# Interleaving the next pair's first graph product with the two tiles' attention products on TensorE

## The chip, the cores and the metric

The kernel runs on one core of a Trainium2 chip. The metric is the device time of one launch in microseconds (us); less is better. Five engines work side by side, each with its own instruction queue: TensorE (PE: matrix products and transposes), VectorE (DVE), ScalarE (ACT), GpSimd (POOL) and SyncE (SP, which only issues transfers here).

## The reference, cut to what matters

A graph layer over N = 3327 nodes with 256 features (padded here to 26 tiles of 128 rows). It runs two steps, each of which adds three products to the residual:

```python
S = S + eye(n)
Rf = S / clip(S.sum(axis=1, keepdims=True), 1e-12)
Rb = S / clip(S.sum(axis=0), 1e-12)[:, None]
Xf, Xb, Xa = X, X, X
for s in range(2):
    logits = (Xa @ W1) @ W2 @ (Xa @ W3).T
    # per row: keep the largest softmax entries up to a mass of 0.9, softmax over them
    A = top_p_softmax(logits, 0.9)
    Xf = Rf @ Xf;  Xb = Rb @ Xb;  Xa = A @ Xa
    Z = Z + Xf @ U1[s] + Xb @ U2[s] + Xa @ U3[s]
out = x + layernorm(X + Z) * gamma + beta
```

`S` is the adjacency input. `X` is the layer norm of the input `x`, cut off below at zero.

## The kernel before

The 26 row tiles are taken as 13 pairs (`TILES = 2`, `GROUPS = 13`). All engines run the same list of slots, once for each of the two steps. Slot g does three stages at once, for three neighbouring pairs:

- **end**, pair g-1: `attend(a)` on TensorE for tile a = 0, 1. It transposes the kept weights in `e` (through `tr`, copied by ScalarE to `pt`) and multiplies them by the features into `ax`. Then the projections `op` by U1, U2, U3. ScalarE copies `op` to `part` (step 0, L664) or `fin` (step 1, L667) and raises `op_copied`. VectorE's `finish()` waits for it.
- **solve**, pair g: VectorE finds each row's threshold (`probe`, `bracket`, `collect`, `window`, `threshold`) and `keep()` writes the kept weights into `e` and raises `kept_ready`, for both tiles at once in step 0 (L1179), tile by tile in step 1 (L1187).
- **begin**, pair g+1: `logits(a, k)` on TensorE, issued piece by piece inside `attend(a)`, copied to `e` by ScalarE (L634); VectorE's `row_max(a)` (L820) over them; ScalarE's exponentials (L680) and early probes (L698). And the graph product `sg`: 26 products of the adjacency slabs with the features (L541) and one with the identity (L545, L549) for each tile.

Each product on fp32 operands stands in the trace as two MATMUL records, so a tile's 26 products are 52 records. In step 0 a graph product has 257 columns (Xf and Xb are the same there, and a column of ones gives the row sums), in step 1 it has 512.

TensorE's queue in a slot is: attend(0) with the logits of the next pair's tile 0, attend(1) with those of tile 1, the projections of both tiles, the graph product of tile 0, the graph product of tile 1. VectorE's queue in a slot is: the last early probe and the further probes, `bracket`, `collect(0)`, `row_max(0)`, `collect(1)`, `row_max(1)`, `finish()`, `window`, `threshold`, `keep`. Slot g's attend(0) waits for `kept_ready`, which VectorE raises at the end of slot g-1. So the two queues meet twice in each slot: VectorE waits for `op_copied` in `finish()`, and TensorE waits for `kept_ready` at the next slot's first transpose.

The adjacency of one tile comes in four parts (`PARTS = 4`) through two buffers `slab`; the load of a part waits until the part two before it is used. SyncE issues these loads in one queue with the stores of `xs` and `part` (step 0) and the loads of `part` and `xres` (step 1). ScalarE copies the graph product of pair g, scaled, from `sg` to `gr` (L619) in slot g, during attend(1); TensorE's next graph product into the same bank waits for that (`gr_ready`).

Slot -1 and slot 0 have no attend: TensorE does logits and graph products only. Slots 12 and 13 have no begin.

Of the kernel before, what the change touches and what calls it, by code (L numbers as in the profile page):

```python
# [35 lines left out]
D = 256  # L36
DH = D // P
DA = 64
TILES = 2
GROUPS = NT // TILES  # L40
PARTS = 4
# [37 lines left out]
def gnn_program(nc, x, adjt, w1, w2d, w3d, u1, u2, u3, gamma, beta, ident_in, out):  # L79
# [6 lines left out]
    with ExitStack() as ctx:  # L86
# [214 lines left out]
        def _(sp):  # L301
# [8 lines left out]
            for step in range(2):  # L310

                if step:
                    sp.wait_ge(pt_used, entries_before(1, 0))
                sp.dma_start(u12[:, :, 0:D], u1[step].rearrange("(c p) n -> p c n", p=P)).then_inc(u_loaded, 16)
                sp.dma_start(u12[:, :, D:2 * D], u2[step].rearrange("(c p) n -> p c n", p=P)).then_inc(u_loaded, 16)
                sp.dma_start(u3s[:, :, :], u3[step].rearrange("(c p) n -> p c n", p=P)).then_inc(u_loaded, 16)
                if step:

                    sp.wait_ge(ratio_ready, 1)  # L320
                    for a in range(TILES):
                        sp.wait_ge(xs_stored[a], 16 * GROUPS)
                        sp.wait_ge(part_stored[a], 16 * GROUPS)
                    sp.dma_start(xa[:, :, :], xa_dram.rearrange("t p d -> p t d")).then_inc(xa_loaded, 16)

                for i, (c, n) in enumerate(PREP):
                    sp.wait_ge(prep_lo, NC * step + i + 1)
                    k = n // P
                    sp.dma_start(q_hi[c // P:c // P + k].rearrange("t p n -> p t n"),
                                 q_hs[:, i % 2, 0:n].bitcast(F32).rearrange("p (t n) -> p t n", n=P)).then_inc(q_stored[i % 2], 16)  # L330
                    sp.dma_start(q_lo[c // P:c // P + k].rearrange("t p n -> p t n"),
                                 q_ls[:, i % 2, 0:n].bitcast(F32).rearrange("p (t n) -> p t n", n=P)).then_inc(q_stored[i % 2], 16)
                wait_queries_stored(sp, step)

                def slot(g, par, end, solve, begin, step=step):
                    def load_slab(a, p):

                        n = PARTS * per_tile(step, g + 1, a) + p
                        wait(sp, slab_used, n - 1)
                        j, blocks = SLAB[p]  # L340
                        sp.dma_start(slab[p % 2][:, 0:blocks, :],
                                     adjt[bass.ds(TILES * (g + 1) + a, 1), :, j:j + blocks].rearrange("t p b n -> p (t b) n")
                                     ).then_inc(slab_loaded[p % 2], 16)

                    if begin:
                        for a in range(TILES):
                            t = TILES * (g + 1) + a

                            wait(sp, lg_done, NC * (per_tile(step, g + 1, a) - TILES + 1))
                            sp.dma_start(qh[a][:, :].bitcast(F32), q_hi[bass.ds(t, 1)].rearrange("t p n -> p (t n)")).then_inc(q_loaded[a], 16)  # L350
                            sp.dma_start(ql[a][:, :].bitcast(F32), q_lo[bass.ds(t, 1)].rearrange("t p n -> p (t n)")).then_inc(q_loaded[a], 16)
                        load_slab(0, 0)
                        load_slab(0, 1)
                    if step and end and (not isinstance(g, int) or g >= 2):
                        store_out(g - 2)
                    if end:
                        for a in range(TILES):
                            t = TILES * (g - 1) + a
                            if step == 0:
                                sp.wait_ge(xs_ready, per_tile(step, g - 1, a) + 1)  # L360
                                sp.dma_start(xa_dram[bass.ds(t, 1)].rearrange("t p d -> p (t d)"), xs[a][:, :]).then_inc(xs_stored[a], 16)
                            else:

                                wait(sp, y_ready, TILES * (g - 1) + a - TILES + 1)
                                sp.dma_start(part[a][:, :], part_dram[bass.ds(t, 1)].rearrange("t p d -> p (t d)")).then_inc(part_loaded[a], 16)
                                wait(sp, y_done, TILES * (g - 1) + a - TILES + 1)
                                sp.dma_start(xres[a], x3[bass.ds(t, 1)].rearrange("t p d -> p (t d)")).then_inc(part_loaded[a], 16)
                    if begin:
                        for a in range(TILES):
                            for p in range(PARTS):  # L370
                                if a or p >= 2:
                                    load_slab(a, p)
                    if end:
                        for a in range(TILES):
                            t = TILES * (g - 1) + a
                            if step == 0:
                                sp.wait_ge(part_ready, per_tile(step, g - 1, a) + 1)
                                sp.dma_start(part_dram[bass.ds(t, 1)].rearrange("t p d -> p (t d)"), part[a][:, :]).then_inc(part_stored[a], 16)
                    if step and end and not begin and not solve:
                        store_out(GROUPS - 1)  # L380

                def store_out(pair):
                    for a in range(TILES):
                        t = TILES * pair + a
                        sp.wait_ge(y_done, t + 1)
                        sp.dma_start(out[bass.ds(t, 1)].rearrange("t p d -> p (t d)"), y[a]).then_inc(out_stored[a], 16)

                slots(slot, sp)
# [5 lines left out]
        def _(pe):  # L394
            pe.wait_ge(loaded, 7 * 16)
            for step in range(2):
# [41 lines left out]
                def slot(g, par, end, solve, begin, step=step):  # L438
# [31 lines left out]
                    def logits(a, k):  # L470
# [6 lines left out]
                        pe.matmul(lg[i][:, 0:n], qh[a][:, :], kt[:, c:c + n], start=True, stop=False)  # L477
                        pe.matmul(lg[i][:, 0:n], ql[a][:, :], kt[:, c:c + n], start=False, stop=True).then_inc(lg_done, 1)  # L478

                    for a in range(TILES):  # L480
                        if end:
                            attend(a)
                        elif begin:
                            for k in range(NC):
                                logits(a, k)
                    if end:

                        base = entries_before(step, g - 1) + TILES * PASSES
# [36 lines left out]
                                                         start=False, stop=d == DH - 1)  # L525
                                last.then_inc(pt_used, 1)
                    if begin:

                        for a in range(TILES):

                            wait(pe, gr_ready, per_tile(step, g + 1, a) - TILES + 1)
                            for p, (first, blocks) in enumerate(SLAB):
                                pe.wait_ge(slab_loaded[p % 2], 16 * (PARTS // 2 * per_tile(step, g + 1, a) + p // 2 + 1))
                                for b in range(blocks):
                                    j = first + b
                                    if step:
                                        rhs = feat[:, j, 0:2 * D + 2].rearrange("p (c d) -> p c d", c=2)[:, :, 0:D]
                                        dst = sg[a][:, :].rearrange("p (c d) -> p c d", c=2)
                                    else:
                                        rhs, dst = feat[:, j, 0:D + 1], sg[a][:, 0:D + 1]  # L540
                                    last = pe.matmul(dst, slab[p % 2][:, b, :], rhs, start=j == 0, stop=False)  # L541
                                last.then_inc(slab_used, 1)
                            if step == 0:
                                own = feat[:, bass.ds(TILES * (g + 1) + a, 1), 0:D + 1].rearrange("p t d -> p (t d)")
                                pe.matmul(sg[a][:, 0:D + 1], ident[:, :], own, start=False, stop=True).then_inc(sg_added, 1)  # L545
                            else:
                                own = feat[:, bass.ds(TILES * (g + 1) + a, 1), 0:2 * D + 2].rearrange(
                                    "p t (c d) -> p (t c) d", c=2)[:, :, 0:D]
                                pe.matmul(sg[a][:, :].rearrange("p (c d) -> p c d", c=2), ident[:, :], own,  # L549
                                          start=False, stop=True).then_inc(sg_added, 1)  # L550

                slots(slot, pe)

# [2 lines left out]
        def _(act):  # L556
# [9 lines left out]
            for step in range(2):  # L566
# [36 lines left out]
                def slot(g, par, end, solve, begin, step=step):  # L603
# [32 lines left out]
                    for a in range(TILES):  # L636
                        if end:
                            base = entries_before(step, g - 1)
                            for k in range(PASSES):
                                copy_bank(base + a * PASSES + k, (a * PASSES + k) % 2, min(BLOCKS, NT - k * BLOCKS))  # L640
                                if begin and k >= 1:
                                    copy_logits(a, k - 1)
                                if solve and a == 1 and 1 <= k <= halves * TILES:
                                    graph((k - 1) // halves, (k - 1) % halves)

                            act.wait_ge(pt_used, ax_done(step, g - 1, a))
# [647 lines left out]
```

## Time and profile before

| | before |
|---|---|
| median of 3 runs | 2630.84 us (2630.23 to 2631.69) |
| the profiled execution's own time | 2630.55 us |
| its span in the trace | 2628.9 us |
| TensorE matmul busy | 2112.5 us, 80% |
| VectorE busy | 2048.6 us, 78% |
| ScalarE busy | 1248.7 us, 47% |

Busy time is an average over all stages. Two engines stand near 80% of the span, so neither is the bound throughout by this table alone; which of them waits for the other is read from the waits in single slots. 1.65 us of the execution lie outside the span.

### The profile page before, as it was taken

All of it is one profiled execution on the core that took longest, in us unless ns stands there. A gap on an engine that the chain in (4) does not pass through costs nothing.

```text
span 2628.9 us, 31611 instructions
## 1 busy us (share of the span) xinstructions
PE 2112.5 (80%) x8594; PEld 1488.5 (57%) x8594; DVE 2048.6 (78%) x5675; ACT 1248.7 (47%) x1710; POOL 127.1 (5%) x171
## 2 busy tenths in 40 slices
PE   2759995989999989146898999595999999999555
PEld 1447774777777777033346646363565566566244
DVE  1388888778888877851688888888898889889883
ACT  3445553555555555014355665353655655655321
POOL 1010000000000000000000000000000000000001
PEclk9989997999999999568999999797999999999877
DMA  5443441554444433003220221111112211211100
GB/s 123 118 118 88 109 109 58 121 120 92 112 111 107 111 91 83 10 2 106 82 79 14 60 58 41 47 33 40 49 38 58 58 40 46 72 42 37 33 17 21
DMA packets 94434, 181.01 MB, mean 69 GB/s; under 512 B 8832, under 2 KB 54336, under 8 KB 94272
## 3 DMA queue, kind: packets, MB, share of 16 engines
q1 hardware_dynamic: 86784, 135.07, 17.7%
q0 software_dynamic: 7488, 44.31, 8.8%
q14 instruction: 124, 1.02, 0.1%
q8 instruction: 38, 0.62, 0.1%
HBM read 158.89 MB, written 20.45 MB: 68 GB/s over the span
## 4 chain that ended last, share of the span: by engine, by line
DVE 37%; PE 37%; issue 10%; DVEq 6%; ACT 5%; DMA 4%; SPq 0%; ACTq 0%; POOL 0%; POOLq 0%
PE ax L464 15%; PE sg L541 9%; DVE w L866 6%; DVE e L1161 5%; DVE found L1014 5%; DVE w L1010 3%; PE tr L444 3%; DVE negmax L820 3%; DMA slab<-in_adjt 3%; DVEq L805 2%; PE op L513 2%; PE lg L477 2%; PE lg L478 2%; ACT pt L607 1%; DVEq L1012 1%
## 5 line engine op out<-in xcount | busy, mean ns | idle before, releaser
L541 PE MATMUL sg<-feat,slab 128*128 128x257 f32 (+1 forms) x2704 | 898.3, 489 | 41.3 <-DMA slab<-in_adjt 41.2
L541 PEld LDWEIGHTS sg<-feat,slab 128*128 128x128 f32 x2704 | 508.5, 190 | 416.7 <-issue 320.4
L698 ACT ACTIVATE junk<-e,minus_t 128x3327 bf16<-128x3327 f32 x144 | 442.4, 3072 | 236.8 <-DVE minus_t L859 150.3
L444 PE MATMUL tr<-ident,e 128*128 128x128 f32 x1352 | 206.5, 280 | 271.4 <-DVEq L1179 155.5
L634 ACT ACTIVATE e<-lg 128x512 f32<-128x512 f32 (+1 forms) x364 | 204.0, 566 | 445.8 <-PE lg L478 445.2
L607 ACT ACTIVATE pt<-tr 128x512 f32<-128x512 f32 (+1 forms) x442 | 238.2, 556 | 292.2 <-PE tr L444 292.0
L464 PE MATMUL ax<-xa,pt 128*128 128x256 f32 x1352 | 337.4, 393 | 49.2 <-ACT pt L607 49.2
L444 PEld LDWEIGHTS tr<-ident,e 128*128 128x128 f32 x1352 | 171.1, 145 | 318.4 <-DVEq L1179 123.7
L464 PE MATMUL ax<-feat,pt 128*128 128x256 f32 x1352 | 328.9, 385 | 6.9 <-ACT pt L607 6.9
L866 DVE SCALAR_TENSOR_TENSOR w<-e,tx 128x3327 f32<-128x3327 f32 x84 | 309.5, 3684 | 7.6 <-issue 0.6
L464 PEld LDWEIGHTS ax<-xa,pt 128*128 128x128 f32 x1352 | 253.7, 197 | 86.7 <-ACT pt L607 36.1
L464 PEld LDWEIGHTS ax<-feat,pt 128*128 128x128 f32 x1352 | 247.1, 192 | 42.8 <-ACT pt L607 8.9
L1014 DVE MAX8 found<-w 128x8 f32<-128x416 f32 (+1 forms) x512 | 258.8, 579 | 4.7
L1010 DVE SCALAR_TENSOR_TENSOR w<-e,small 128x3327 f32<-128x3327 f32 x64 | 235.6, 3681 | 3.7 <-issue 0.4
L477 PE MATMUL lg<-kt,qh 128*128 128x512 f32 (+1 forms) x364 | 203.5, 559 | 22.6 <-DMA ql<-q_lo 16.7
L820 DVE TENSOR_REDUCE negmax<-e 128x1 f32<-128x3327 f32 x52 | 188.2, 3619 | 29.7 <-ACT e L634 26.0
L1161 DVE SCALAR_TENSOR_TENSOR e<-e,small 128x3327 f32<-128x3327 f32 x52 | 189.5, 3682 | 1.9
L680 ACT ACTIVATE e<-e,negmax 128x3327 f32<-128x3327 f32 x52 | 159.6, 3070 | 1.7
L478 PE MATMUL lg<-kt,ql 128*128 128x512 f32 (+1 forms) x364 | 140.2, 385 | 0.0
L1171 DVE TENSOR_TENSOR e<-e,w 128x3327 f32<-128x3327 f32 x28 | 101.5, 3625 | 2.1
L477 PEld LDWEIGHTS lg<-kt,qh 128*128 128x128 f32 x364 | 70.9, 195 | 48.0 <-ACT e L634 19.7
L741 POOL TENSOR_TENSOR fin<-fin,gb 128x256 f32<-128x256 f32 x26 | 19.5, 749 | 1517.5 <-DVE fin L1219 1517.5
(248 smaller groups left out, 1859.7 us busy)
## 6 DMA issues: line engine op xcount, KB each, us to landing
slab<-in_adjt SPq DMA_DIRECT2D x104, 448.0 KB, 3.4
xa<-in_adjt POOLq DMA_DIRECT2D x52, 832.0 KB, 8.6
slab<-in_adjt SPq DMA_DIRECT2D x104, 384.0 KB, 3.2
part_dram<-part SPq DMA_DIRECT2D x26, 256.0 KB, 4.0
part<-part_dram SPq DMA_DIRECT2D x26, 256.0 KB, 3.0
xa<-in_x SPq DMA_DIRECT2D x1, 3328.0 KB, 15.5
qh<-q_hi SPq DMA_DIRECT2D x52, 64.0 KB, 2.7
ql<-q_lo SPq DMA_DIRECT2D x52, 64.0 KB, 2.9
```

The costliest lines, as they stand in the source:

```text
L444: last = pe.transpose(tr[i][:, b * P:(b + 1) * P], s, ident[:, :])
L464: last = pe.matmul(ax[:, a * D:(a + 1) * D], pt[i][:, b * P:(b + 1) * P], values, start=j == 0, stop=j == NT - 1)
L477: pe.matmul(lg[i][:, 0:n], qh[a][:, :], kt[:, c:c + n], start=True, stop=False)
L541: last = pe.matmul(dst, slab[p % 2][:, b, :], rhs, start=j == 0, stop=False)
L607: act.activation(pt[i][:, 0:blocks * P], tr[i][:, 0:blocks * P], ACT.Copy).then_inc(tr_copied, 1)
L634: act.activation(es[a][:, c:c + m], lg[(a * NC + k) % 2][:, 0:m], ACT.Copy).then_inc(lg_copied, 1)
L698: act.activation(junk[:, 0:N], es[a][:, 0:N], fn, bias=minus_t[:, a:a + 1], accum_out=into[:, a:a + 1]).then_inc(probed, 1)
L820: dve.tensor_reduce(negmax[1 - par][:, a:a + 1], e[1 - par][a][:, 0:N], AX_X, ALU.max, negate=True).then_inc(max_ready, 1)
L866: each(lambda a: dve.scalar_tensor_tensor(w[:, 0:N], es[a][:, 0:N], tx[:, 0, a, k:k + 1], es[a][:, 0:N], ALU.is_le, ALU.mult, accum_out=T[ ...
L1010: dve.scalar_tensor_tensor(w[:, 0:N], es[a][:, 0:N], T["u"][:, a:a + 1], es[a][:, 0:N], ALU.is_lt, ALU.mult, accum_out=T["W"][:, a:a + 1])
L1014: dve.max(found[:, a, 8 * i:8 * (i + 1)], w[:, i * SEG:min(N, (i + 1) * SEG)])
L1161: dve.scalar_tensor_tensor(es[a][:, 0:N], es[a][:, 0:N], T["t"][:, a:a + 1], es[a][:, 0:N], ALU.is_ge, ALU.mult, accum_out=T["mge"][:, a:a ...
```

## The change

TensorE's graph product of the next pair's tile 0 moves from the end of the slot to the place between attend(0) and attend(1) (in slots without an end stage, between the logits of tile 0 and those of tile 1). The graph product of tile 1 stays last. ScalarE copies the previous pair's `sg` to `gr` during attend(0) instead of attend(1), and SyncE issues all four slab loads of tile 0 in one piece ahead of the other transfers of the slot.

```diff
@@ SyncE
-                        load_slab(0, 0)
-                        load_slab(0, 1)
+                        for p in range(PARTS):
+                            load_slab(0, p)
                     if step and end and (not isinstance(g, int) or g >= 2):
                         store_out(g - 2)
...
                     if begin:
-                        for a in range(TILES):
-                            for p in range(PARTS):
-                                if a or p >= 2:
-                                    load_slab(a, p)
+                        for p in range(PARTS):
+                            load_slab(1, p)
@@ TensorE
+                    def graph(a):
+
+                        wait(pe, gr_ready, per_tile(step, g + 1, a) - TILES + 1)
+                        for p, (first, blocks) in enumerate(SLAB):
+                            pe.wait_ge(slab_loaded[p % 2], 16 * (PARTS // 2 * per_tile(step, g + 1, a) + p // 2 + 1))
...
                     for a in range(TILES):
                         if end:
                             attend(a)
                         elif begin:
                             for k in range(NC):
                                 logits(a, k)
+                        if begin and a == 0:
+                            graph(0)
                     if end:
...
                     if begin:
-
-                        for a in range(TILES):
-
-                            wait(pe, gr_ready, per_tile(step, g + 1, a) - TILES + 1)
...
+                        graph(1)
@@ ScalarE
-                                if solve and a == 1 and 1 <= k <= halves * TILES:
+                                if solve and a == 0 and 1 <= k <= halves * TILES:
                                     graph((k - 1) // halves, (k - 1) % halves)
```

TensorE's queue in step 0, slot 1, from the end of attend(0) to the beginning of attend(1), before (`ax` is the attention product, `lg` the logits, `tr` the transposes):

```order
L464 MATMUL ax<-feat,pt 128x256 x2
L477 MATMUL lg<-kt,qh 128x256
L478 MATMUL lg<-kt,ql 128x256
L444 MATMUL tr<-ident,e 128x128 x8
L464 MATMUL ax<-feat,pt 128x256 x4
L477 MATMUL lg<-kt,qh 128x512
```

The same place after the change:

```order
L462 MATMUL ax<-feat,pt 128x256 x2
L475 MATMUL lg<-kt,qh 128x256
L476 MATMUL lg<-kt,ql 128x256
L490 MATMUL sg<-feat,slab 128x257 x26
L494 MATMUL sg<-feat,ident 128x257
L442 MATMUL tr<-ident,e 128x128 x8
L462 MATMUL ax<-feat,pt 128x256 x4
L475 MATMUL lg<-kt,qh 128x512
```

The 27 products of tile 0 now stand ahead of attend(1), and so ahead of the logits of tile 1 and of both tiles' projections.

SyncE's queue in the same slot, before (`xs` is the attention result on its way to `xa_dram`, `part` the projected sum):

```order
L341 DMA slab<-in_adjt 128x768
L341 DMA slab<-in_adjt 128x896
L361 DMA xa_dram<-xs 128x256 x2
L341 DMA slab<-in_adjt 128x768
L341 DMA slab<-in_adjt 128x896
L341 DMA slab<-in_adjt 128x768
L341 DMA slab<-in_adjt 128x896
L341 DMA slab<-in_adjt 128x768
L341 DMA slab<-in_adjt 128x896
L378 DMA part_dram<-part 128x512 x2
```

and after:

```order
L341 DMA slab<-in_adjt 128x768
L341 DMA slab<-in_adjt 128x896
L341 DMA slab<-in_adjt 128x768
L341 DMA slab<-in_adjt 128x896
L361 DMA xa_dram<-xs 128x256 x2
L341 DMA slab<-in_adjt 128x768
L341 DMA slab<-in_adjt 128x896
L341 DMA slab<-in_adjt 128x768
L341 DMA slab<-in_adjt 128x896
L376 DMA part_dram<-part 128x512 x2
```

Parts 2 and 3 of tile 0 are now issued ahead of the stores of `xs`.

## Rows read from the trace of the kernel before

**Rows 1.** The page, busy us (share of the span) and instructions by engine.

```profile
PE 2112.5 (80%) x8594; PEld 1488.5 (57%) x8594; DVE 2048.6 (78%) x5675; ACT 1248.7 (47%) x1710; POOL 127.1 (5%) x171
```

**Rows 2.** Waits, whole run: us in total, times, longest us.

```profile
PE tr L444 <- DVEq L1179: 155.5, 8, 96.0
...
PE tr L444 <- DVEq L1187: 115.8, 5, 35.8
...
DVE part L1195 <- ACT part L664: 66.2, 15, 35.7
...
PE sg L541 <- DMA slab<-in_adjt: 41.2, 47, 4.8
```

**Rows 3.** Timeline, PE, one slot of step 0: start us, us, instruction.

```profile
517.85 1.09 PE L444 MATMUL tr<-ident,e 128*128 128x128 f32 x8
...
561.21 5.80 PE L541 MATMUL sg<-feat,slab 128*128 128x257 f32 x26
...
574.27 2.76 PE L541 MATMUL sg<-feat,slab 128*128 128x257 f32 x12
...
588.01 0.59 PE L545 MATMUL sg<-feat,ident 128*128 x2
590.81 1.09 PE L444 MATMUL tr<-ident,e 128*128 128x128 f32 x8 [2.21 <-DVEq L1179]
```

**Rows 4.** Timelines, ACT and DVE, the same slot.

```profile
553.55 0.38 ACT L634 ACTIVATE e<-lg 128x255 f32<-128x255 f32 x1
...
561.41 0.60 ACT L664 ACTIVATE part<-op 128x512 f32<-128x512 f32 x1 [2.94 <-PE op L516]
556.36 3.62 DVE L820 TENSOR_REDUCE negmax<-e 128x1 f32<-128x3327 f32 x1
...
562.04 0.43 DVE L1195 TENSOR_TENSOR part<-part,feat 128x256 f32<-128x256 f32 x1 [1.73 <-ACT part L664]
```

**Rows 5.** Timelines, PE and ACT: three slot starts after a wait, one slot's end.

```profile
444.70 1.97 PE L444 MATMUL tr<-ident,e 128*128 128x128 f32 x8 [30.42 <-DVEq L1179]
...
950.12 1.09 PE L444 MATMUL tr<-ident,e 128*128 128x128 f32 x8 [3.12 <-DVEq L1179]
...
1380.18 1.97 PE L444 MATMUL tr<-ident,e 128*128 128x128 f32 x8 [4.74 <-DVEq L1187]
490.39 0.60 ACT L664 ACTIVATE part<-op 128x512 f32<-128x512 f32 x1 [2.94 <-PE op L516]
```

**Rows 6.** Windows, columns PE, PEld, DVE, ACT, POOL busy, PEclk, DMA, GB/s.

```profile
444.60:448.60 4.00, 3.90 (x13) 3.23 (x14) 2.42 (x18) 1.20 (x2) 0.00 (x0) 0.50 0.02 6
2185.30:2278.20 92.90, 88.06 (x325) 56.77 (x324) 82.57 (x203) 55.67 (x71) 4.33 (x6) 0.98 0.17 48
```

**Rows 7.** Timelines, DVE and PE, one slot of step 1.

```profile
2181.65 3.62 DVE L1171 TENSOR_TENSOR e<-e,w 128x3327 f32<-128x3327 f32 x1
...
2243.37 0.75 DVE L1202 TENSOR_TENSOR fin<-fin,part 128x256 f32<-128x256 f32 x2
2236.57 22.50 PE L541 MATMUL sg<-feat,slab 128*128 128x512 f32 x52
2259.77 22.50 PE L541 MATMUL sg<-feat,slab 128*128 128x512 f32 x52
```

**Rows 8.** Timelines, PE and ACT, another slot of step 1, whose start was waited for.

```profile
1810.91 1.97 PE L444 MATMUL tr<-ident,e 128*128 128x128 f32 x8 [24.89 <-DVEq L1187]
1862.24 0.38 ACT L667 ACTIVATE fin<-op 128x256 f32<-128x256 f32 x1 [2.67 <-PE op L524]
...
1870.29 3.07 ACT L680 ACTIVATE e<-e,negmax 128x3327 f32<-128x3327 f32 x1
```

**Rows 9.** Timelines, DVE: start of slot 0 in step 0, slot -1 of step 1.

```profile
133.85 0.23 DVE L812 TENSOR_SCALAR small<-sg 128x1 f32<-128x1 f32 x2 [4.95 <-PE sg L545]
1273.52 3.62 DVE L820 TENSOR_REDUCE negmax<-e 128x1 f32<-128x3327 f32 x1 [1.19 <-ACT e L634]
```

**Rows 10.** Timeline, DVE, slot 1 of step 1.

```profile
1435.92 0.76 DVE L1202 TENSOR_TENSOR fin<-fin,part 128x256 f32<-128x256 f32 x2
```

More of the change, by code:

```diff
@@ L478, in logits @@
                         pe.matmul(lg[i][:, 0:n], ql[a][:, :], kt[:, c:c + n], start=False, stop=True).then_inc(lg_done, 1)
+                    def graph(a):
+                        wait(pe, gr_ready, per_tile(step, g + 1, a) - TILES + 1)
+                        for p, (first, blocks) in enumerate(SLAB):
+                            pe.wait_ge(slab_loaded[p % 2], 16 * (PARTS // 2 * per_tile(step, g + 1, a) + p // 2 + 1))
+                            for b in range(blocks):
+                                j = first + b
+                                if step:
+                                    rhs = feat[:, j, 0:2 * D + 2].rearrange("p (c d) -> p c d", c=2)[:, :, 0:D]
+                                    dst = sg[a][:, :].rearrange("p (c d) -> p c d", c=2)
+                                else:
+                                    rhs, dst = feat[:, j, 0:D + 1], sg[a][:, 0:D + 1]
+                                last = pe.matmul(dst, slab[p % 2][:, b, :], rhs, start=j == 0, stop=False)
+                            last.then_inc(slab_used, 1)
+                        if step == 0:
+                            own = feat[:, bass.ds(TILES * (g + 1) + a, 1), 0:D + 1].rearrange("p t d -> p (t d)")
+                            pe.matmul(sg[a][:, 0:D + 1], ident[:, :], own, start=False, stop=True).then_inc(sg_added, 1)
+                        else:
+                            own = feat[:, bass.ds(TILES * (g + 1) + a, 1), 0:2 * D + 2].rearrange(
+                                "p t (c d) -> p (t c) d", c=2)[:, :, 0:D]
+                            pe.matmul(sg[a][:, :].rearrange("p (c d) -> p c d", c=2), ident[:, :], own,
+                                      start=False, stop=True).then_inc(sg_added, 1)
                     for a in range(TILES):
@@ L527, in slot @@
                     if begin:
-                        for a in range(TILES):
-                            wait(pe, gr_ready, per_tile(step, g + 1, a) - TILES + 1)
[L532 to L550, printed above, removed]
+                        graph(1)
                 slots(slot, pe)
```

## The prediction

> **What bounds the kernel now.** I read the busy times first: TensorE 80%, VectorE 78% [rows 1]. Neither is full, so I went to the waits. TensorE's large ones are for `kept_ready` at a slot's first transpose, 155.5 us in step 0 and 115.8 us in step 1; VectorE's is for `op_copied` in `finish()`, 66.2 us over 15 times; and 41.2 us of TensorE's time are waits for slabs inside the graph products [rows 2]. So the two engines wait for each other in turn. The timelines of single slots show the loop.
>
> Take a slot of step 0. TensorE starts attend(0) at 517.85, ends both attends and the projections at about 561.4, and then does the two graph products from 561.21 to 588.6, after which it waits until 590.81 for `kept_ready` [rows 3]. ScalarE's second copy of `op` ends at 562.01. VectorE has ended `row_max(1)` at 559.98 and its second part of `finish()` waits 1.73 us, until 562.04, for that copy [rows 4]. Everything behind it on VectorE (window, threshold, keep) leads to the `kept_ready` at 590.8. The loop that sets the slot is therefore
>
> attend(0), attend(1), projections, ScalarE's copy (44.2 us, 517.85 to 562.01), then VectorE's tail (28.8 us here, to 590.8).
>
> The graph products, 27.4 us, lie beside VectorE's tail. They are free where they stand: two graph products are about as long as the tail. Of the eleven slots with all three stages in step 0, TensorE is late for `kept_ready` in four, by 0.4 to 1.0 us.
>
> In step 1 the loop is looser at one place. The first `kept_ready` of the slot in rows 7 comes 3.6 us after the start of the first L1171, at 2185.3. The projections are done and the second graph stage starts at 2236.57; ScalarE's last copy ends about 0.6 us later, at 2237.15. VectorE comes to `finish()` only at 2243.3, 6.2 us later, straight from its own work [rows 7]. Here VectorE is the bound with about 6 us of slack, and TensorE is nearly as long: 88.06 us busy in 92.9 [rows 6].
>
> **What the change moves.** Nothing is added or taken out on any engine. The graph product of tile 0 goes from the covered place behind the projections to a place inside the first half of the loop. By TensorE's order everything behind it is later by its length: attend(1), tile 1's logits, both projections. VectorE waits for two of these, `row_max(1)` for the logits and `finish()` for `op_copied`.
>
> *Step 0, one slot.* The length of tile 0's graph product is 574.27 - 561.21 = 13.1 us, with its slab waits [rows 3]. Part 2 can be loaded only when part 0 is used, in either order, so I keep these waits. In the slot above tile 1's logits would be in `e` at 553.9 + 13.1 = 567.0, so `row_max(1)` (ready at 556.36) would run from there to 570.6; the second copy of `op` ends at 562.0 + 13.1 = 575.1 and is again what comes last [rows 4]. The loop is longer by the whole 13.1 us. There is no slack to pay from, as `finish()` waits today. Eleven slots: 144 us.
>
> *Step 0, the clock.* TensorE will wait for `kept_ready` at each slot's start: 13 us more loop, the same work. Such starts are in the trace. After a wait of 30.42 us the first eight records of transposes take 1.97 us instead of 1.09, after 4.74 us too, after 3.12 us not [rows 5]; the granted clock of the 4 us from 444.6 is 0.50, that is 1.2 instead of 2.4 GHz [rows 6]. The price is read from the slot: 444.70 to 490.99 is 46.3 us from the start to the last copy of `op` [rows 5], against 44.2, so 2.1 us. Nine of the eleven slots start warm today (the other two, the one at 444.7 among them, start after a long wait) and will start cold: 19 us; slot 12 too: 2 us. Against it, the lateness of TensorE in four slots goes: -3 us.
>
> *Step 1, one slot.* The graph product is 2259.77 - 2236.57 = 23.2 us long [rows 7]. A slot whose start was waited for has its last copy of `op` at 1862.62, 51.7 us after the start at 1810.91 [rows 8]; ScalarE's second round of early probes and the cold start are both in it. With 23.2 us more, and 0.1 us to react, VectorE passes into `finish()` 75.0 us after `kept_ready`. Today it gets there after 2243.3 - 2185.3 = 58.0 us [rows 7]. So a slot is longer by 17.0 us: the 23.2 us less the 6 us of slack. Ten slots: 170 us. Slot 1 has no normalisation of an earlier pair ahead of it: VectorE arrives at 1435.9, 55.7 us after `kept_ready` at 1380.15 [rows 5, 10], so 19.3 us. Behind `finish()` VectorE needs the exponentials of both new tiles. In rows 8 the second one ends 10.8 us after the last copy, having waited for `row_max(1)`, which will now be done earlier; VectorE asks for it some 10 us behind `finish()`. That is 0 to 1 us a slot; I take 0, since the wait inside the 10.8 us goes.
>
> *Slots -1.* With no attend, the product goes between the logits of tile 0 and of tile 1. In step 0 `row_max(1)` and all behind it on VectorE is 13 us later, of which the 4.95 us that VectorE waits for the graph products at 133.85 are paid [rows 9]: 8 us. In step 1 `row_max(1)` at 1273.52 is 23.2 us later [rows 9] and nothing behind it waits today: 23 us. In slots 0 the product also stands ahead of tile 1's logits, but VectorE asks for these only after two collects, so 0; without that cover each would cost up to the product's length, 13 and 23 us.
>
> *The transfers.* SyncE now issues the four parts of tile 0 before the stores of `xs` and the loads of `part`; part 2 must wait until part 0 is used in the middle of the slot, and the queue behind it waits too. The loads of `part` are needed at `finish()`, which comes an attend and two projections (over 25 us) later; the store of `out` that ScalarE waits for before it writes `fin` has the whole of attend(1). I cost them at 0; if they came last it would be a transfer's few us in each of 11 slots, up to 40 us. In return tile 1's parts 0 and 1 are loaded ahead, but at the slot's end TensorE has some 13 us to spare, so that gives 0. ScalarE's `gr` copies move from attend(1) to attend(0), beside copies that wait for TensorE: 0.
>
> **The sum.** 144 + 19 + 2 - 3 = 162 us for step 0's slots, 8 for its slot -1; 170 + 19 = 189 for step 1's slots, 23 for its slot -1. Together 382 us. Against the profiled execution's own 2630.55 us (1.65 us outside the span; the median of the runs is 0.3 us above it) that is 3012 us, 14.5% slower.
>
> **The rivals.**
>
> *A. The waits for slabs go and TensorE paces the slots: faster.* The engine with the highest busy share is TensorE, and both products now begin with two parts in place. If TensorE's own length set the slots, the change would give back part of the 41.2 us [rows 2]: at best 2630.6 - 41.2 = 2589 us. It would decide from the point where VectorE reaches `finish()` later than `op_copied` plus the product, 13 us in step 0 and 23 us in step 1. The rows show -1.7 and +6.2 us. Chance 0.02. The Trainium skill, Perfetto Trace Analysis, section Optimization Strategies under Optimizing DMA Performance, gives as the general goal to keep the matmul engine as highly utilized as possible. By that rule alone filling TensorE's slab waits is a gain, and this rival is what it would come to; the trace speaks against it, since those waits lie beside VectorE's tail.
>
> *B. Only step 0 pays.* If in step 1 VectorE could take the later projections in stride, the sum is 172 us and the time 2802 us. It needs 23 us of slack where rows 7 show 6.2. Chance 0.02. A weaker form, some unseen slack of several us a slot, ends between 2930 and 2980 us: chance 0.04.
>
> *C. The transfers become late.* SyncE's queue is held up in the middle of the slot, and `part` or the stores come last, or parts 2 and 3 wait longer. A few us in 22 slots, 40 to 80 us more: 3050 to 3090 us. For it speaks that the waits for slabs already exist, against it the 25 us between. Chance 0.07.
>
> *D. The clock costs more.* If each slot ran cold for 8 us instead of the 4 of rows 6, 2 us more in 20 slots, 3050 us: chance 0.03. The Trainium skill, TensorE: Matmul & The Clock Gate, section HAM oscillation, says that a loop whose every round holds an idle stretch of TensorE pays the warm-up each round; the row of the slot at 444.7 prices one such round at 2.1 us, which is the figure in my sum.
>
> **How the numbers follow.** The forecast has 0.82; B and its weak form 0.06, C 0.07, D 0.03, A 0.02. The likeliest case's own range is 2990 to 3030 us: 1 us a slot either way in 22 slots. For 8 in 10 I take 2980 to 3040 us. 0.2% (5 us) is about what a measurement can tell from no change; the chances are 0.02 faster, 0.01 same, 0.97 slower.
>
> **What the profile after would show.** VectorE waits in every full slot at L820 for ScalarE's copy of tile 1's logits (about 9 to 12 us) and again in `finish()` (a few us). TensorE waits at each slot's first transpose, some 13 us in step 0 and 17 us in step 1, and its first transposes take 1.97 us. Full slots of step 0 without a second window last 86 to 88 us instead of 71 to 74, those of step 1 110 instead of 93. The slab waits fall and it doesn't matter. I am wrong if VectorE is found not to wait at `finish()`, or if the slots grow by much less than the product's length.

## The result, and the profile after

The changed kernel takes 3067.85 us (median of 4 runs, 3066.74 to 3069.69) against 2630.53 us before (4 runs on the same chip), a ratio of 1.1666 with a 95% interval of 1.1651 to 1.1681: slower by 16.7%. The forecast was 3012 us with a range of 2980 to 3040 us. The direction and the loop that pays were right; one term was too small, and the time lies 56 us above the forecast, outside the range. The profiled execution spans 3065.1 us, 436 us more than before.

The page of the changed kernel, with the head, the busy times and the chain that ended last:

```profile
span 3065.1 us, 31611 instructions
PE 2175.4 (71%) x8594; PEld 1531.8 (50%) x8594; DVE 2049.5 (67%) x5675; ACT 1249.0 (41%) x1710; POOL 151.8 (5%) x171
...
PE 49%; DVE 25%; issue 10%; ACT 7%; DMA 5%; DVEq 4%; ACTq 0%; SPq 0%; POOL 0%; POOLq 0%
```

VectorE and ScalarE work as long as before [rows 1]; VectorE's share fell from 78% to 67% because it waits. TensorE's busy time rose by 63 us with the same instructions, at a mean granted clock of 0.865 instead of 0.929.

The waits of the whole run, as in [rows 2] (us in total, times, longest):

```profile
DVE negmax L821 <- ACT e L635: 402.0, 26, 24.0
...
PE tr L442 <- DVEq L1180: 305.6, 13, 95.9
PE tr L442 <- DVEq L1188: 289.4, 13, 42.0
...
DVE part L1196 <- ACT part L665: 89.3, 26, 35.5
DVE cols L1200 <- ACT fin L668: 80.3, 12, 33.5
...
PE sg L490 <- DMA slab<-in_adjt: 67.0, 47, 5.0
```

Two things are to be seen. VectorE now waits 402 us in `row_max` for tile 1's logits and again in `finish()`, and TensorE waits at every slot's first transpose (13 times of 13 in each step): the loop has grown and both engines stand still in it. And the last row contradicts the forecast: the waits for slabs did not fall from 41.2 us but rose to 67.0 us.

The timelines of one slot of step 0, TensorE first, then VectorE (start us, us, instruction, wait before it):

```profile
298.16 1.97 PE L442 MATMUL tr<-ident,e 128*128 128x128 f32 x8 [13.79 <-DVEq L1180]
300.05 3.34 PE L462 MATMUL ax<-feat,pt 128*128 128x256 f32 x8
...
317.74 5.80 PE L490 MATMUL sg<-feat,slab 128*128 128x257 f32 x26
326.27 4.55 PE L490 MATMUL sg<-feat,slab 128*128 128x257 f32 x12 [2.73 <-DMA slab<-in_adjt]
332.41 3.30 PE L490 MATMUL sg<-feat,slab 128*128 128x257 f32 x14 [1.58 <-DMA slab<-in_adjt]
335.55 0.59 PE L494 MATMUL sg<-feat,ident 128*128 128x257 f32 x2
335.98 1.04 PE L442 MATMUL tr<-ident,e 128*128 128x128 f32 x8
```

```profile
354.40 3.62 DVE L821 TENSOR_REDUCE negmax<-e 128x1 f32<-128x3327 f32 x1 [18.12 <-ACT e L635]
358.52 0.43 DVE L1196 TENSOR_TENSOR part<-part,feat 128x256 f32<-128x256 f32 x1 [0.50 <-ACT part L665]
362.60 0.42 DVE L1196 TENSOR_TENSOR part<-part,feat 128x256 f32<-128x256 f32 x1 [3.66 <-ACT part L665]
```

The slot's first half, from the start to the last copy of `op`, is 362.58 - 298.16 = 64.4 us, where I had 46.3 + 13.1 = 59.4. The difference of 5.0 us is in tile 0's graph product: it holds TensorE from 317.74 to 335.98, 18.2 us instead of the 13.1 of [rows 3]. It waits 4.3 us for slabs instead of 0.8, and in between 12 records take 4.55 us instead of 2.87.

In step 1 the same slot view agrees with the forecast. TensorE, then VectorE:

```profile
1763.37 22.51 PE L490 MATMUL sg<-feat,slab 128*128 128x512 f32 x52
...
1786.57 1.04 PE L442 MATMUL tr<-ident,e 128*128 128x128 f32 x8
...
1847.75 1.96 PE L442 MATMUL tr<-ident,e 128*128 128x128 f32 x8 [12.04 <-DVEq L1188]
```

```profile
1805.01 3.62 DVE L821 TENSOR_REDUCE negmax<-e 128x1 f32<-128x3327 f32 x1 [13.64 <-ACT e L635]
1812.97 0.17 DVE L1200 COPY cols<-ratio 128x2 f32<-128x2 f32 x1 [4.34 <-ACT fin L668]
```

The product is 23.2 us long as in [rows 7], VectorE enters `finish()` 76.2 us after the slot's start at 1736.75 (forecast 75.0), and the slot lasts 111.0 us (forecast 110).

The bill by stages, from the starts of VectorE's row sums (step 0) and of TensorE's slots (step 1) in the two traces:

| stage | forecast | changed kernel |
|---|---|---|
| step 0, to slot 1 (200.23, now 207.08) | +8 | +6.9 |
| step 0, slots 1 to 11 (822.5, now 1035.2) | +160 | **+212.7** |
| step 0, slot 12 | +2 | +2.6 |
| step 1, to slot 1 (224.0, now 246.3) | +23 | +22.3 |
| step 1, slots 1 to 11 (1113.6, now 1305.1) | +189 | +191.5 |

One term is off, by 53 us.

### The profile page after: what moved, and what is told of

It is laid out like the page before. It is cut to its first block, busy times and chain, and to the rows that moved or that the text cites. A ratio compares the mean times of both kernels' runs of the same rounds, so it can differ in the third digit from the quotient of the medians.

```text
span 3065.1 us, 31611 instructions
## 1 busy us (share of the span) xinstructions
PE 2175.4 (71%) x8594; PEld 1531.8 (50%) x8594; DVE 2049.5 (67%) x5675; ACT 1249.0 (41%) x1710; POOL 151.8 (5%) x171
## 4 chain that ended last, share of the span: by engine, by line
PE 49%; DVE 25%; issue 10%; ACT 7%; DMA 5%; DVEq 4%; ACTq 0%; SPq 0%; POOL 0%; POOLq 0%
PE ax L462 20%; PE sg L490 12%; DVE e L1162 6%; PE tr L442 5%; DMA slab<-in_adjt 3%; PE lg L475 2%; PE lg L476 2%; DVE found L1015 2%; DVE w L1011 2%; DVE w L867 2%; ACT e L681 2%; PE op L536 2%; ACT pt L608 2%; DVEq L806 2%; PE op L544 2%
## 5 line engine op out<-in xcount | busy, mean ns | idle before, releaser
L490 PE MATMUL sg<-feat,slab 128*128 128x257 f32 (+1 forms) x2704 | 917.9, 497 | 67.3 <-DMA slab<-in_adjt 67.0
L490 PEld LDWEIGHTS sg<-feat,slab 128*128 128x128 f32 x2704 | 519.5, 194 | 442.4 <-issue 312.4
L442 PE MATMUL tr<-ident,e 128*128 128x128 f32 x1352 | 224.8, 298 | 595.0 <-DVEq L1180 305.6
L442 PEld LDWEIGHTS tr<-ident,e 128*128 128x128 f32 x1352 | 186.3, 155 | 653.8 <-issue 320.6
L821 DVE TENSOR_REDUCE negmax<-e 128x1 f32<-128x3327 f32 x52 | 188.2, 3619 | 404.0 <-ACT e L635 402.0
L462 PE MATMUL ax<-xa,pt 128*128 128x256 f32 x1352 | 347.3, 402 | 68.9 <-ACT pt L608 68.9
L462 PE MATMUL ax<-feat,pt 128*128 128x256 f32 x1352 | 340.7, 395 | 3.6 <-ACT pt L608 3.6
L867 DVE SCALAR_TENSOR_TENSOR w<-e,tx 128x3327 f32<-128x3327 f32 x84 | 309.4, 3684 | 7.6 <-issue 0.6
L462 PEld LDWEIGHTS ax<-feat,pt 128*128 128x128 f32 x1352 | 255.3, 198 | 43.0 <-ACT pt L608 7.1
```

The costliest lines, as they stand in the source:

```text
L442: last = pe.transpose(tr[i][:, b * P:(b + 1) * P], s, ident[:, :])
L462: last = pe.matmul(ax[:, a * D:(a + 1) * D], pt[i][:, b * P:(b + 1) * P], values, start=j == 0, stop=j == NT - 1)
L867: each(lambda a: dve.scalar_tensor_tensor(w[:, 0:N], es[a][:, 0:N], tx[:, 0, a, k:k + 1], es[a][:, 0:N], ALU.is_le, ALU.mult, accum_out=T[ ...
```

## The experiments

**Why tile 0's product got longer in step 0.** GpSimd loads the same adjacency tiles in step 0, four transfers of 832 KB a slot, adding them up for the column sums. It does so after it has copied `gr`, which ScalarE writes in the slot, and the change moved that copy from attend(1) to attend(0). GpSimd's issues in the changed kernel, in the slot above:

```profile
309.91 1.75 POOL L735 DMA_DIRECT2D xa<-in_adjt  x2
317.38 0.86 POOL L735 DMA_DIRECT2D xa<-in_adjt  x1 [5.72 <-DMA xa<-in_adjt]
321.35 0.86 POOL L735 DMA_DIRECT2D xa<-in_adjt  x1 [3.11 <-DMA xa<-in_adjt]
```

In the kernel before, a slot that starts at 272.61:

```profile
298.17 1.75 POOL L734 DMA_DIRECT2D xa<-in_adjt  x2
305.62 0.86 POOL L734 DMA_DIRECT2D xa<-in_adjt  x1 [5.70 <-DMA xa<-in_adjt]
310.00 0.86 POOL L734 DMA_DIRECT2D xa<-in_adjt  x1 [3.52 <-DMA xa<-in_adjt]
```

There the graph stage begins at 316.13 and the loads are about done. Windows of the kernel before (PE, PEld, DVE, ACT, POOL busy, PEclk, DMA share, GB/s):

```profile
312.00:316.00 4.00, 3.17 (x13) 1.88 (x12) 2.75 (x2) 1.08 (x2) 0.00 (x0) 1.00 1.04 216
316.00:320.00 4.00, 4.00 (x20) 3.50 (x19) 2.73 (x21) 3.54 (x5) 0.00 (x0) 1.00 0.34 68
```

In the changed kernel they run into the product. Its windows:

```profile
320.00:324.00 4.00, 3.54 (x17) 2.74 (x15) 3.93 (x9) 0.00 (x0) 0.86 (x1) 1.00 1.05 210
324.00:328.00 4.00, 1.73 (x5) 1.43 (x6) 3.92 (x3) 0.00 (x0) 0.00 (x0) 0.84 0.97 245
328.00:332.00 4.00, 2.83 (x8) 1.93 (x7) 4.00 (x2) 0.00 (x0) 0.00 (x0) 0.73 0.80 223
```

The DMA engines are full while parts 2 and 3 of the slab are on their way, TensorE stands, and its granted clock falls for the next matmuls. Whether this is the cause and not the new order of SyncE's loads, the next run decides: GpSimd's loads are held until the product is done.

```diff
                     if begin and step == 0:
+                        if end:
+                            pool.wait_ge(sg_added, per_tile(0, g + 1, 0) + 1)
                         for a in range(TILES):
```

> The changed kernel, but in the full slots of step 0 GpSimd starts its loads of the adjacency for the column sums only when tile 0's graph product is done. Theory (collision): in the changed kernel ScalarE's earlier copies of the graph product let GpSimd start these four loads of 832 KB at the beginning of the slot, beside the slab loads of the product that now stands in the loop; the product takes 18.2 us instead of 13.1 by it. With the loads behind it, the product is back at 12.5 to 13.5 us, a slot of step 0 at about 86 us, the time at 3005 to 3020 us. Rival 1 (the order of SyncE's own loads stretches the product): no change, 3068 us. Rival 2 (the clock, by longer idle stretches at the slot's start): no change, 3068 us.

Measured: 3009.5 us (3008.3 to 3010.3), ratio 1.1441 [1.1424, 1.1459]. The product in the same slot:

```profile
312.68 5.80 PE L490 MATMUL sg<-feat,slab 128*128 128x257 f32 x26
318.65 2.87 PE L490 MATMUL sg<-feat,slab 128*128 128x257 f32 x12 [0.17 <-DMA slab<-in_adjt]
322.30 3.30 PE L490 MATMUL sg<-feat,slab 128*128 128x257 f32 x14 [0.78 <-DMA slab<-in_adjt]
325.44 0.59 PE L494 MATMUL sg<-feat,ident 128*128 128x257 f32 x2
```

It is back at 13.2 us; SyncE's order is unchanged, so rival 1 is out, and the starts are as cold as before (1.97 us), so rival 2 is out. Slots 1 to 11 of step 0 take 980.1 us, +158 against the forecast +160. The waits for slabs fall to 32.4 us, below the 41.2 us of before, and the kernel is still 14.4% slower. The collision is worth 58 us, which covers the whole miss of 56.

**The collision without the product in the loop.** The same loads in the kernel before, held until the first projection is copied, so that they meet the graph stage at its old place:

```diff
                     if begin and step == 0:
+                        if end:
+                            pool.wait_ge(op_copied, per_tile(0, g - 1, 0) + 1)
```

> The kernel before, with GpSimd's column loads of step 0 held until the first projection is copied out, so that they run beside the two graph products at the slot's end. Theory (the collision alone, with no product in the loop): the two products take some 5 us more; TensorE has about 0 to 2 us to spare before kept_ready, so 3 to 5 us in each of eleven slots, 2660 to 2690 us, and TensorE's waits for slabs rise from 41 to over 80 us. Rival (these loads only hurt in the new order): 2630 us.

Measured: 2684.8 us, ratio 1.0204 [1.0187, 1.0221]. Its waits and the first product of one slot:

```profile
PE sg L541 <- DMA slab<-in_adjt: 87.2, 56, 6.6
```

```profile
397.09 5.80 PE L541 MATMUL sg<-feat,slab 128*128 128x257 f32 x26
406.70 4.55 PE L541 MATMUL sg<-feat,slab 128*128 128x257 f32 x12 [3.82 <-DMA slab<-in_adjt]
412.86 3.30 PE L541 MATMUL sg<-feat,slab 128*128 128x257 f32 x14 [1.60 <-DMA slab<-in_adjt]
```

54 us more by the timing of four transfers alone, in the kernel before, and all of it in the eleven full slots of step 0 (876.2 us instead of 822.5). So the stretch needs neither the product in the loop nor the new order of SyncE's loads, only these loads in the same window.

**The other direction: ScalarE's part of the change alone**, on the kernel before:

```diff
-                                if solve and a == 1 and 1 <= k <= halves * TILES:
+                                if solve and a == 0 and 1 <= k <= halves * TILES:
```

> The kernel before with ScalarE's part of the change alone: it copies the graph product out of sg during attend(0) instead of attend(1). GpSimd's column loads then start 18 us earlier in the slots of step 0 and end before the graph products at the slot's end. Theory (collision): TensorE's waits for slabs fall from 41 us to 25 to 35 us; the time changes by no more than what TensorE is late for kept_ready in four slots, 0 to -5 us. Rival (slab waits don't depend on these loads): waits stay at 41 us and the time is the same.

Measured: 2630.4 us, ratio 1.0000 [0.9991, 1.0009]; the slab waits are 40.9 us. The theory's gain doesn't exist: GpSimd's loads were already out of the graph stage's way. The 41 us of slab waits before do not depend on these loads, as the rival says. That they come from the chain of the two slab buffers is my reading; no run tests it.

**Does the cost run through `finish()` or through tile 1's logits?** Tile 0's product stands behind attend(1), ahead of the projections, and ScalarE's copies are back in attend(1):

```diff
                     for a in range(TILES):
                         if end:
                             attend(a)
...
-                        if begin and a == 0:
-                            graph(0)
+                    if begin:
+                        graph(0)
```

> The changed kernel with tile 0's graph product one place later, behind attend(1) and ahead of the projections; ScalarE's copies of the graph product are back in attend(1). Tile 1's logits are as early as before, op_copied is late by the product. Theory (the loop runs through finish()): the whole product still costs, except in the two slots -1: 11 slots of step 0 at 13 to 16 us plus 2 us of cold clock, 189 us in step 1, so 2980 to 3015 us; row_max(1) doesn't wait. Rival (what costs is that tile 1's logits come late for row_max and the exponentials): 2630 to 2680 us.

Measured: 3055.3 us, ratio 1.1615 [1.1595, 1.1636]; above both. Its waits:

```profile
DVE part L1196 <- ACT part L665: 305.7, 26, 37.0
...
DVE cols L1200 <- ACT fin L668: 225.6, 12, 33.5
...
PE sg L490 <- DMA slab<-in_adjt: 87.5, 42, 8.0
...
DVE negmax L821 <- ACT e L635: 26.4, 6, 11.8
```

VectorE waits for tile 1's logits no more than before (26.4 us), and the time is still lost, now all in `finish()`. So the late `op_copied` is enough, and the rival is out. Step 1's eleven slots cost 192 us as in the changed kernel. The size was again missed in step 0: the product now begins 37 us into the slot, while GpSimd's loads are running (issued from 320.3 to 331.7 in the slot that starts at 292.6), and took 17 to 23 us, with one part's wait of 7.5 us in that slot. With these loads held back as above:

> The kernel with tile 0's graph product behind attend(1) and ahead of the projections (3055.3 us), with GpSimd's column loads held until that product is done. Theory: its excess over 2980 to 3015 us was the same collision, at its worst there (a part waited 7.5 us, the product took 22 us), so a slot of step 0 goes back to about 86 us, and the time to 2978 to 2995 us. Rival (putting the product ahead of the projections costs by itself): above 3030 us.

Measured: 2990.3 us, ratio 1.1364 [1.1345, 1.1383], within the expectation. It is 19 us below the 3009.5 us of the first run: the slots -1, where the product now stands behind both tiles' logits, are 28 us shorter, and the eleven slots of step 0 are 10 us longer. Those 10 us lie in VectorE's tail, in the gap ahead of its L1121, where it waits for nothing that the profile shows: 57.9 us over 26 times, against 47.8 in the first run. In the slot that ends at 664.36 the gap is 6.48 us where it was 3.85, and the DMA share is 0.92 in it (645.0 to 650.5). That busy DMA engines stretch the gap is a guess, and no run tests it. Tile 0's product takes 13.2 to 13.6 us in all eleven slots.

**Do the steps add up?** The change in step 1 alone, step 0 as before:

```diff
-                        if begin and a == 0:
+                        if begin and a == 0 and step == 1:
                             graph(0)
```

> The change in step 1 alone; step 0 is as before. Theory: the steps add up, step 1 costs 22 us in its first slot and 191 us in its eleven full slots, so 2630.5 + 214 = 2844 us (2835 to 2855), and step 0's span is that of before. Rival (step 1 carries over some of step 0's cost, or the reverse): more than 15 us off that.

Measured: 2844.4 us, ratio 1.0812 [1.0795, 1.0828], as expected: the steps add up.

**Is it the slack that sets the price in step 1?** Only the first part, or the first two parts, of tile 0's product are moved, in step 1 alone, with SyncE's order as before (shown for one part; the other run has 2 in its place):

```diff
+                        if begin and a == 0 and step == 1:
+                            graph(0, 0, 1)
...
                     if begin:
+                        graph(0, 1 if step else 0, PARTS)
                         graph(1)
```

> The kernel before with only the first of tile 0's four parts (6 of 26 products, 5.2 us) between the two attends, in step 1 alone. Theory (VectorE has 6.2 us of slack at finish() in step 1, and a moved product costs only what exceeds it): a full slot costs nothing, but slot -1, where nothing hides it, costs 5 us and slot 1, with 3.5 us of slack, 2 us: 2637 us (2633 to 2641). Rival (each us that is moved costs a us): 11 x 5.2 + 5 = 62 us more, 2692 us.

> As the run before, with the first two parts (13 of 26 products, 11.2 us) between the attends in step 1. Theory (slack of 6.2 us): 5 to 5.2 us in each of ten slots, 8 in slot 1, 11 in slot -1, together 70 us: 2701 us (2692 to 2710). Rival (each us costs): 12 x 11.2 = 134 us more, 2764 us. Rival (half as far, half the whole step's 214 us): 2738 us.

Measured: one part 2636.1 us (ratio 1.0022 [1.0013, 1.0031]), two parts 2703.9 us (ratio 1.0281 [1.0265, 1.0297]). VectorE's waits in `finish()` of step 1, one part and then two parts:

```profile
DVE cols L1206 <- ACT fin L674: 35.3, 2, 33.2
```

```profile
DVE cols L1206 <- ACT fin L674: 79.1, 12, 32.3
```

With one part the wait appears only once beside the last slot's (33 us there before, too); with two it appears in all twelve. 5.2 us moved cost 5.4 us in all, 11.2 us moved cost 73 us, 23.2 us moved cost 214 us. That is the whole length once, in slot -1 (5.1, 12.3 and 23.9 us by the starts of slot 1), and what exceeds the slack in the eleven full slots together (0.9, 60.4 and 190.1 us); neither rival (62 us; 134 or 107 us) fits.

**What the clock costs.** 24 matmuls on data at hand, whose result nobody reads, fill TensorE's wait at the slot's end, first on the changed kernel, then with GpSimd's loads held, then 31 of them in step 0:

```diff
                     if begin:
                         graph(1)
+                        if solve:
+                            for _ in range(24):
+                                pe.matmul(ax[:, 0:D], ident[:, :], feat[:, 0, 0:D], start=True, stop=True)
```

> The changed kernel with 24 matmuls of 128x256 on data at hand, whose result nobody reads, at the end of TensorE's slot (slots 0 to 11 of both steps), about 11 us of the 12 to 14 us that TensorE waits there. Theory (the cold start costs 2.1 us where attend(0) begins at once): step 0's first transposes take 1.09 us again in the slots without a second window, eight to ten slots, and the time falls by 15 to 25 us to 3043 to 3053 us; in step 1 ScalarE's early probes hold the first attention products for 5 us anyway, so 0 to 1 us a slot. Rival (the slow start is not on the loop, or is not the clock's): 3068 us. Rival (the filler itself makes attend(0) late): above 3070 us.

Measured: 3067.8 us, no change. The filler still left 1.9 to 5.9 us of waiting at most starts, and only two of the eleven slots of step 0, those at 387.42 and 599.24, ran their attend(0) at full clock; in the other nine it took 18.8 to 20.3 us, as without filler. In the two warm slots the product gave most of the gain back. The first of them:

```profile
387.42 1.09 PE L442 MATMUL tr<-ident,e 128*128 128x128 f32 x8 [2.06 <-DVEq L1183]
...
405.15 5.79 PE L490 MATMUL sg<-feat,slab 128*128 128x257 f32 x26
415.50 5.08 PE L490 MATMUL sg<-feat,slab 128*128 128x257 f32 x11 [4.55 <-DMA slab<-in_adjt]
```

attend(0) is 17.7 us here (405.15 - 387.42) against 19.6 at 298.16, but the next part of the slab is waited for 4.55 us instead of 2.73: the loads that hold it up end when they end. The last copy of `op` ends 63.6 us after the start in this slot, where it ended 63.8 us after it without filler. A gain ahead of a transfer that is late is hardly a gain.

> The filler again (24 matmuls whose result nobody reads at the end of TensorE's slot), now on the kernel whose GpSimd loads wait for tile 0's graph product (3009.5 us). Theory: in the filled kernel before, the warm start did save 2 us, and the slab waits in tile 0's product gave them back, since the product then began earlier against loads that were still running. Without those loads the saving stays: 1.5 to 2.1 us in eight to ten slots of step 0, 2990 to 2998 us. Rival (the cold start costs nothing on the loop): 3009 us.

Measured: 3004.5 us, 5 us below the same kernel without filler, less than expected. 24 matmuls left TensorE 3.2 to 5.9 us of waiting in eight of the eleven slots of step 0 (two others, behind a longer VectorE tail, had 12 and 34), and only one slot ran at full clock throughout.

> As the run before, with 31 instead of 24 filler matmuls at the end of step 0's slots, as 24 still left TensorE 3.2 to 5.9 us of waiting before kept_ready and only one of eleven slots ran warm throughout (57.3 us from its start to the last copy of op, against 58.5 to 59.6 us in the others). Theory (the cold clock costs 1.8 us a slot): with under 1 us of waiting left, seven to nine of the eleven slots run warm at 57.2 to 57.6 us, and the time is 2990 to 2998 us. Rival (the one warm slot was chance; the clock costs nothing on the loop): 3004 us as with 24.

Measured: 2999.8 us (2998.1 to 3000.9), 2 us above the expectation. Seven of eleven slots take 17.7 to 17.8 us to the graph product, six of them 57.4 to 57.6 us to the last copy of `op`; without filler the eleven take 58.5 to 59.7, 59.1 in the mean. The cold start costs 1.7 us in step 0, where I had 2.1. In step 1 the filler gives nothing clear of noise: the eleven slots take 1304.1 us with it against 1305.1 on the changed kernel, and 1303.4 against 1303.5 with the loads held. There ScalarE's probes hold the first attention product anyway (5.50 us at 1744.21 in the changed kernel).

## Why the prediction was wrong in its size, step by step

- **The loop** (attend(0), attend(1), projections, copy, VectorE's tail): right. VectorE waits in all slots where the forecast said, and the runs with the product at a third place and with a quarter and a half of it show that a moved product costs its length less VectorE's slack, 0 in step 0 and about 6 us in step 1. The waits at L821 are longer than I wrote: 17 to 18 us in step 0 and 12 to 16 in step 1, instead of 9 to 12. VectorE comes to them when it did before (38.1 us into the slot at 298.16, 38.5 us into the one at 517.85), so in step 0 the longer wait is the longer product and the cold start: with GpSimd's loads held it is 12 to 13 us. They are not what sets the slot.
- **Step 1**: right in its cost. 189 us forecast, 191.5 measured; 23 and 22.3 for slot -1. Only TensorE's wait at the slot's start is shorter than I wrote, 12 to 14 us in most slots instead of 17.
- **The clock**: the price of 2.1 us was read from one slot; the fillers measure 1.7. And nine slots were one too many. I took the slot at 950.12 for warm because its first transposes take 1.09 us [rows 5], but its last copy of `op` ends at 996.15, 46.0 us after the start, and the granted clock from 953 to 955 is 0.50: it was cold already, only a little later. Eight times 1.7 us are 14, not 19. With 144 and -3 that makes 155 us, where the run with GpSimd's loads held shows 158. Rival D, a dearer clock, is out by the same figures.
- **Step 0, one slot**: this is the step that failed. I wrote "Part 2 can be loaded only when part 0 is used, in either order, so I keep these waits", which looked at SyncE's queue alone and took the product's 13.1 us as fixed. The product is 18.2 us long at its new place in the slot at 298.16, and 17 to 19 us in the eleven full slots. I followed ScalarE's moved `gr` copies only as far as ScalarE ("beside copies that wait for TensorE: 0"), and not to who is released by them. GpSimd waits for `gr_ready`, and its four 832 KB loads stand behind that wait; they begin 11.8 us after the slot's start where they began at 25.6 us (309.91 - 298.16, 298.17 - 272.61), and fall on the product. The run that holds them back puts the cost of this at 58 us: without the collision the kernel takes 3009.5 us, and the forecast was 3012.
- **Rival C** (parts 2 and 3 wait longer) named the symptom and the time, 3050 to 3090 us, with a chance of 0.07, but for another reason, SyncE's queue. SyncE's order is innocent: it is the same in the run at 3009.5 us.
- **Rival A**, faster by TensorE's filled waits, is out: with GpSimd's loads held the slab waits did fall, from 41.2 to 32.4 us, and the kernel was 14.4% slower all the same. By the Trainium skill, Perfetto Trace Analysis, section Optimization Strategies under Optimizing DMA Performance, one should optimize the engines that block the critical path when the matmul engine waits for others; the trace agrees with that half of the rule, since TensorE's 305.6 and 289.4 us at the slots' starts are waits for VectorE, and the new order of TensorE's own work raised them from 155.5 and 115.8. No run made VectorE's part shorter.
- **Rival B**: its sum is 162 + 8 = 170 us and its time 2801 us, not 172 and 2802. Step 1 paid 191.5 us in its full slots, so it is out by far more than that.

## What to carry to other kernels

Work that lies beside another engine's tail is free only there; moved ahead of a result that this engine waits for, it costs its length less the slack at that wait, so read the slack first. When an edit moves a copy, follow its semaphore to every engine that waits for it, and to the transfers that those issue behind the wait, then lay their window over the stage that is on the path. A stage that is fed by transfers has no fixed length: look at the DMA share of the window in which it will stand before taking its old length over. And do not call a start warm by its first instructions alone; read the granted clock of the stretch behind them.

## What the runs showed of the hardware that was not expected

- Four transfers of 832 KB beside the slab loads hold the DMA share at 0.97 to 1.05 and stretch a product of 13.1 us to 18.2, and to nearly 23 at the worst place. Of the 5.1 us, 3.5 are waits for slabs and most of the rest is the clock: behind 2.73 us without matmuls, up to 326.27, the granted clock of the next 4 us is 0.57, close to the half that the start at 444.6 shows [rows 6], so most of this stretch ran at 1.2 GHz, and 12 records took 4.55 instead of 2.87 us. In the last filler run a wait of 1.64 us (at 917.72) was followed by 4 us at 0.68.
- GpSimd's 128x256 copies, 0.40 and 0.41 us at their old place, took 1.27 and 2.41 us in the changed kernel's slot at 298.16, and the second ended at 309.96, as VectorE's pass over `e` (L867, 306.01 to 309.69) ended. The Trainium skill, SBUF — State Buffer, section Who interferes with whom, says that a VectorE instruction with two SBUF inputs contends with a GpSimd instruction that reads SBUF; the trace agrees, with a copy that lasts until the pass is over. No engine waits for GpSimd in step 0's slots, but its four loads stand behind these copies, so a copy that ends 2 us later starts them 2 us later; what that changes in the collision no run tells.
